# First FFN layer of a graph-attention and expert kernel: float32r halves instead of scaled float16 halves

### Which function is being tuned?

```python
x = x + gnn(layernorm(x), adj, W, a, ln_g, ln_b, W1, b1, W2, b2, W3, b3, 64)
x = x + ffn(layernorm(x), Wr, br, W1, b1, g1, be1, m1, v1, W2, b2, ..., Wo, bo)

def ffn(x, ...):                            # x: 8 batches, 2048 positions, 128
    w = softmax(mean(x, axis=0) @ Wr + br)  # one weight per position and expert (8 experts)
    h = relu(bn(einsum('bfd,edh->bfeh', x, W1) + b1, g1, be1, m1, v1))
    h = relu(bn(einsum('bfeh,ehk->bfek', h, W2) + b2, g2, be2, m2, v2))
    y = einsum('bfeh,ehd->bfed', h, Wo) + bo
    return einsum('bfed,fe->bfd', y, w)
```

### What was edited?

The first layer's weights arrive as they are used, not turned, so neither scales nor turns are left. ScalarE copies them into float32r high halves, and GpSimd subtracts these from the weights for the low halves, behind the additions xb.0 and xb.1 in its list. x_hi and x_lo are float32r too. L1 keeps its three passes, its operands are float32r.

```diff
-        e1t = sb("e1t", [P, NE, P])
-        e1_abs = sb("e1_abs", [P, NE, P], BF16)
-        sums1 = sb("sums1", [P, NE])
-        u1_col = sb("u1_col", [P, NE])
-        s1u_col = sb("s1u_col", [P, NE])
-        e1_hi = sb("e1_hi", [P, NE, P], F16)
-        e1_lo = sb("e1_lo", [P, NE, P], F16)
+        e1 = sb("e1", [P, NE, P])
+        e1_hi = sb("e1_hi", [P, NE, P], F32R)
+        e1_lo = sb("e1_lo", [P, NE, P], F32R)
...
-        x_hi = sbs(2, "x_hi", [P, N], F16)
-        x_lo = sbs(2, "x_lo", [P, N], F16)
+        x_hi = sbs(2, "x_hi", [P, N], F32R)
+        x_lo = sbs(2, "x_lo", [P, N], F32R)
...
-                if name == "e1_turn":
...
-                    for e in range(NE // 2):
-                        mm = pe.transpose(E1_PSUM[i][:, e, :], half_of(e1t, i)[:, e, :], ident[:, :])
-                    mm.then_inc(s.e1_turned, 1)
...
-                if name == "e1_abs":
+                if name == "e1_hi":
                     act.wait_ge(s.e1_landed, 16)
-                    for e in range(NE):
-                        done = act.activation(e1_abs[:, e, :], e1t[:, e, :], ACT.Abs, accum_out=sums1[:, e:e + 1])
-                    done.then_inc(s.e1_summed, 1)
-                if name == "e1_cols":
...
-                if name == "e1_hi":
-                    act.wait_ge(s.e1_turned, i + 1)
-                    act.activation(half_of(e1_hi, i), E1_PSUM[i], ACT.Copy).then_inc(s.e1_hi_ready, 1)
+                    act.activation(half_of(e1_hi, i), half_of(e1, i), ACT.Copy).then_inc(s.e1_hi_ready, 1)
                 if name == "h1":
...
-                                   scale=s1u_col[:, e:e + 1]).then_inc(s.h1_ready, 1)
+                                   scale=s_col[:, 0, e:e + 1]).then_inc(s.h1_ready, 1)
...
-                    dve.tensor_tensor(x_lo[g % 2][:, :], bank("c", g)[:, :], x_hi[g % 2][:, :], ALU.subtract
+                    dve.tensor_tensor(x_lo[g % 2][:, :], bank("c", g)[:, :], x_hi[g % 2][:, :].bitcast(F32), ALU.subtract
...
-                if name == "scales1":
...
-                if name == "e1_lo":
-                    dve.wait_ge(s.e1_hi_ready, i + 1)
-                    dve.tensor_tensor(half_of(e1_lo, i), E1_PSUM[i], half_of(e1_hi, i), ALU.subtract).then_inc(s.e1_lo_ready, 1)
...
+                if name == "e1_lo":
+                    pool.wait_ge(s.e1_hi_ready, i + 1)
+                    pool.tensor_tensor(half_of(e1_lo, i), half_of(e1, i), half_of(e1_hi, i).bitcast(F32), ALU.subtract
+                                       ).then_inc(s.e1_lo_ready, 1)
...
 PE_ORDER = order("""
...
-    zmix.0 warm.6 mlp2.0 turn.1 warm.4 turn.2 zmlp.0 mix.1 mix.2 e1_turn.0 mlp1.1 zmix.1 e1_turn.1 mlp1.2 mlp2.1
+    zmix.0 warm.6 mlp2.0 turn.1 warm.4 turn.2 zmlp.0 mix.1 mix.2 mlp1.1 zmix.1 mlp1.2 mlp2.1
...
 ACT_ORDER = order("""
-    w_copy fx.0 exp.0 fx.1 e1_abs wa_copy fx.2 mix.0 exp.1 lin1.0 exp.2 lin2.0 e1_cols.0 mix.1 e1_cols.1 mix.2
-    lin1.1 e1_hi.0 lin1.2 lin2.1 e1_hi.1 xt.0 lin2.2 h1.0 h1.1 ex.0 h2_relu.0 h1.2 rw_t.0 h2_relu.1 h1.3 h1.4
+    w_copy fx.0 exp.0 fx.1 e1_hi.0 e1_hi.1 wa_copy fx.2 mix.0 exp.1 lin1.0 exp.2 lin2.0 mix.1 mix.2
+    lin1.1 lin1.2 lin2.1 xt.0 lin2.2 h1.0 h1.1 ex.0 h2_relu.0 h1.2 rw_t.0 h2_relu.1 h1.3 h1.4
...
 DVE_ORDER = order("""
...
-    fleaky.2 bn2 weigh.2 leaky1.0 probs.1 scales1 probs.2 leaky2.0 pt.1 pt.2 stats_z.0 gain.0 x1.0 stats_c.0
-    leaky1.1 e1_lo.0 x1n.0 leaky1.2 leaky2.1 e1_lo.1 x_lo.0 feat.0 leaky2.2 stats_z.1 logit.0 gain.1 rw.0 xw.3
+    fleaky.2 bn2 weigh.2 leaky1.0 probs.1 probs.2 leaky2.0 pt.1 pt.2 stats_z.0 gain.0 x1.0 stats_c.0
+    leaky1.1 x1n.0 leaky1.2 leaky2.1 x_lo.0 feat.0 leaky2.2 stats_z.1 logit.0 gain.1 rw.0 xw.3
...
 POOL_ORDER = order("""
-    consts rstd_a.0 bn_rstd rstd_a.1 rstd_a.2 xb.0 xb.1 rstd_b.0 rstd_c.0 rstd_b.1 rstd_c.1 xb.2 rstd_b.2 rstd_a.3
+    consts rstd_a.0 bn_rstd rstd_a.1 rstd_a.2 xb.0 xb.1 e1_lo.0 e1_lo.1 rstd_b.0 rstd_c.0 rstd_b.1 rstd_c.1 xb.2 rstd_b.2 rstd_a.3
...
-        "e1t": flat_experts(ffn["W1"], (2, 0, 1)),
+        "e1": flat_experts(ffn["W1"], (1, 0, 2)),
```

More of the change, by code:

```diff
@@ L11 @@
 BF16 = mybir.dt.bfloat16
+F32R = mybir.dt.float32r
 CORES = 8
@@ L38 @@
 PACK_FIRST = PACK["bn"].stop
-RANGE_1 = 2.0 ** -5
 BIAS_ON_PE = ()
@@ L100, in __init__ @@
         self.wa_ready = new("wa_ready")
-        self.e1_scaled = new("e1_scaled")
-        self.e1_turned = new("e1_turned")
         self.e1_hi_ready = new("e1_hi_ready")
@@ L117, in __init__ @@
         self.ex_done = new("ex_done")
-        self.e1_summed = new("e1_summed")
-        self.u1_ready = new("u1_ready")
-        self.s1u_ready = new("s1u_ready")
         self.t_ready = new("t_ready")
@@ L150, in __init__ @@
         self.s_ready = new("s_ready")
-        self.iu1_ready = new("iu1_ready")
         self.bn_var = new("bn_var")
@@ L161, in __init__, with build @@
         self.halves_zero = new("halves_zero")
-def build(nc, tok, pack, rows, e1t_in, e2_in, eo_in, out):
+def build(nc, tok, pack, rows, e1_in, e2_in, eo_in, out):
     with ExitStack() as ctx:
@@ L281, in build @@
         WA_PSUM, W_PSUM, WARM_PSUM = Z1[:, 0, 3 * P:4 * P], Z1[:, 0, 0:2 * P + 1], Y[:, :]
-        E1_PSUM = [Z1[:, 1 - h, :].rearrange("p (e h) -> p e h", h=P) for h in range(2)]
         def bank(kind, g):
@@ L297, in per_chunk @@
             return row.unsqueeze(1).broadcast_to([1, GB, P])
-        def per_unit(col):
-            return col.unsqueeze(2).broadcast_to([P, NE, P])
         def by_chunk(t):
@@ L319, in _ @@
             sp.dma_start(tok_in[1][:, :], tok[1]).then_inc(s.tok1_landed, 16)
-            sp.dma_start(flat(e1t), e1t_in).then_inc(s.e1_landed, 16)
+            sp.dma_start(flat(e1), e1_in).then_inc(s.e1_landed, 16)
             sp.dma_start(flat(e2), e2_in).then_inc(s.e2_landed, 16)
@@ L582, in stage @@
                     if i == 0:
-                        act.wait_ge(s.s1u_ready, 1)
+                        act.wait_ge(s.s_ready, 1)
                         act.wait_ge(s.t_ready, 1)
```

### Where does the old version spend its time?

One profiled execution on the slowest core, in us unless ns is written; L12 is line 12 of the kernel. 1 busy time (PEld: TensorE's weight loads), 2 busy tenths in 40 slices (PEclk: granted clock), 3 DMA queues, 4 the chain that ended last, 5 costly groups with the idle time before them and its releaser, 6 DMA issues.

```text
span 134.2 us, 1818 instructions; the slowest of 8 cores (130.8 to 134.2 us)
## 1 busy us (share of the span) xinstructions
PE 128.0 (95%) x531; PEld 66.9 (50%) x532; DVE 83.9 (63%) x285; ACT 82.3 (61%) x184; POOL 27.2 (20%) x33
## 2 busy tenths in 40 slices
PE   5899999899999999999999999999999999999990
PEld 1674694396466444444356634374354444444430
DVE  1938599999899979759917361089685440073242
ACT  3114845837547889678886887256784661875440
POOL 3033826002403074060032300003300000300030
PEclk9999999999999999999999999999999999999998
DMA  4999400000000000000001100000001000020002
GB/s 108 229 287 312 142 0 7 0 0 0 0 0 0 0 2 5 0 0 0 0 0 40 43 0 0 0 0 2 0 5 73 2 5 0 0 78 0 0 0 78
DMA packets 2041, 4.76 MB, mean 35 GB/s; under 512 B 232, under 2 KB 488, under 8 KB 2032
## 3 DMA queue, kind: packets, MB, share of 16 engines
q1 hardware_dynamic: 2016, 4.64, 11.5%
q10 hardware_dynamic: 16, 0.02, 0.1%
HBM read 3.61 MB, written 1.05 MB: 35 GB/s over the span
## 4 chain that ended last, share of the span: by engine, by line
PE 85%; DVE 9%; DMA 2%; issue 1%; POOL 1%; DVEq 0%
PE Y L489 21%; PE Z L480 21%; PE Y L361 6%; PE Z L466 6%; PE Z L467 5%; PE Z L470 5%; PE F L392 2%; PE F L409 2%; DMA packed<-in_pack_dram 2%; PE F L356 2%; PE F L404 2%; PE F L445 1%; PE F L350 1%; PE F L416 1%; PE F L440 1%
## 5 line engine op out<-in xcount | busy, mean ns | idle before, releaser
L480 PE MATMUL Z<-h,e 128*128 128x512 f32 x64 | 32.6, 595 | 0.0
L489 PE MATMUL Y<-h,eo 128*128 128x512 f32 x64 | 31.7, 598 | 0.0
L595 ACT ACTIVATE h_relu<-Z,t_col,s_col 128x512 f32<-128x512 f32 x32 | 24.3, 772 | 7.8 <-PE Z L480 6.5
L588 ACT ACTIVATE h<-Z,t_col,s1u_col 128x512 f32<-128x512 f32 x32 | 24.2, 772 | 6.7 <-PE Z L470 6.7
L809 DVE TENSOR_TENSOR h<-h_relu,route 128x512 f32<-128x512 f32 x32 | 21.1, 687 | 9.8 <-ACT h_relu L595 6.5
L480 PEld LDWEIGHTS Z<-h,e 128*128 128x128 f32 x64 | 11.8, 190 | 8.6 <-issue 6.2
L489 PEld LDWEIGHTS Y<-h,eo 128*128 128x128 f32 x64 | 11.4, 190 | 9.1 <-issue 6.5
L361 PE MATMUL Y<-steady 128*128 128x512 bf16 x36 | 12.5, 499 | 1.5 <-DVE steady L792 1.5
L852 POOL TENSOR_TENSOR residual<-residual,y_bias 128x512 f32<-128x512 f32 x4 | 5.1, 1268 | 36.0 <-ACT residual L550 36.0
L466 PE MATMUL Z<-x_hi,e_hi 128*128 128x512 f16 x32 | 12.2, 382 | 0.0
L467 PE MATMUL Z<-x_hi,e_lo 128*128 128x512 f16 x32 | 12.1, 379 | 0.0
(11 more groups left out here) (161 smaller groups left out, 188.6 us busy)
## 6 DMA issues: line engine op xcount, KB each, us to landing
tok_in<-in_tok_dram SPq DMA_DIRECT2D x3, 384.0 KB, 9.2
out_dram<-out_sb SPq DMA_DIRECT2D x4, 256.0 KB, 2.0
e1t<-in_e1t_dram SPq DMA_DIRECT2D x1, 512.0 KB, 7.2
e<-in_e_dram SPq DMA_DIRECT2D x1, 512.0 KB, 8.5
eo<-in_eo_dram SPq DMA_DIRECT2D x1, 512.0 KB, 10.8
packed<-in_pack_dram SPq DMA_DIRECT2D x1, 265.0 KB, 4.7
tok_in<-in_tok_dram SPq DMA_DIRECT2D x1, 256.0 KB, 3.0
packed<-in_pack_dram SPq DMA_DIRECT2D x1, 168.5 KB, 2.7
```

The source lines that it names most:

```text
L480: pe.matmul(Z2[:, i % 2, :], e2[:, e, :], h1[d][:, :], start=True, stop=True).then_inc(s.z2_done, 1)
L489: pe.matmul(Y[:, :], eo[:, e, :], h2[d][:, :], start=(e == 0), stop=(e == NE - 1)).then_inc(s.y_done, 1)
L588: act.activation(h1[d][:, :], Z1[:, i % 2, :], ACT.Relu, bias=t_col[:, 0, e:e + 1], scale=s1u_col[:, e:e + 1]).then_inc(s.h1_ready, 1)
L595: act.activation(h2_relu[i % RELU_DEPTH][:, :], Z2[:, i % 2, :], ACT.Relu, bias=t_col[:, 1, e:e + 1], scale=s_col[:, 1, e:e + 1]).then_inc ...
```

### How long did it take before?

| what | value |
|---|---|
| time, median of 3 runs | 135.9 us (135.53 to 136.29) |
| span of the profiled execution, slowest core | 134.2 us (all cores: 130.8 to 134.2 us) |
| busy: TensorE matmuls, VectorE, ScalarE, GpSimd | 128.0, 83.9, 82.3, 27.2 us |
| TensorE busy, 20 to 30 us, 30 to 36 us | 9.30 of 10, 5.71 of 6 us |
| TensorE busy, 36 to 120 us | 84.0 of 84 us |
| VectorE busy, 20 to 30 us, 30 to 42 us | 9.54 of 10, 11.22 of 12 us |
| GpSimd busy, 20 to 30 us | 2.35 of 10 us |
| granted clock, mean over the span | 0.997 |

### What was predicted before the run?

TensorE, busy without a gap from about 36 us, bounds the end, with the first layer's start hanging on VectorE; 1.4 - 0.35 - 0.1, near 0.9 us, on 135.9 gives 136.8 us, range 135.0 to 139.0.

### What happened to the run time?

Slower: a run takes 4.3% more time than it did.

The changed kernel takes 141.64 us (141.57 to 141.95) where the kernel before took 136.06 us beside it: a ratio of 1.0426 (1.0392 to 1.0459), 5.6 us slower.

The account below looks back on a forecast made before the run.

Parts of the forecast that it names:

- its 0.9 us: Net delay at the end of the kernel: 1.4 us held, less 0.35 and 0.1 us saved on VectorE, near 0.9 us later.
- GpSimd would hold VectorE in front of the first group's leaky step: The two new GpSimd subtractions, from 22.35 to about 24.9 us, meet VectorE's chain work and delay it by 1.4 us.
- The rival: VectorE slips between GpSimd's operations, losing 0.3 us; later groups start 0.9 us sooner: 135.0 us; faster had chance 0.22.
- carried the delay on to the end as it was: From the first layer's start to the end: TensorE is full, so the net 0.9 us passes through whole.
- a float32r pass keeps the pitch of a float16 pass: First layer: 512-column passes still start 0.22 us apart, so 96 passes cost nothing more.
- a doubling: First layer: twice the pitch makes 96 passes add 21 us; that and anything like it got one chance in ten.
- taking the scale arithmetic off VectorE saves 0.35 us: On VectorE, the next reciprocal is no longer delayed from 25.10 to 25.45 us, saving 0.35 us.
- the sums and scalings on ScalarE and the turns on TensorE would bring nothing: ScalarE waits for others there and the turns run after the chain has passed to VectorE; no saving counted.
- taking the two subtractions off VectorE saves 0.1 us: They leave VectorE late, where x_lo needs ScalarE's copy anyway, so only 0.1 us is saved.
- nothing behind absorbs a shift: Behind the first layer's start TensorE is full, so the net 0.9 us later reaches the end.

### Why was the prediction wrong?

The main cause: the kernel became 5.6 us slower, and some 3.5 us of that come from the place of the two subtractions on GpSimd, where they hold VectorE, and through it TensorE. With these back on VectorE alone the changed kernel took 138.44 us instead of 141.64, 2.1 us over the kernel before in place of 5.6. These 2.1 us are the float32r type: put into the kernel before by itself, it took 138.49 us against 136.35. The direction of the prediction came true, but its 0.9 us had no term for two of the three costs.

- **That GpSimd would hold VectorE in front of the first group's leaky step (an elementwise step on VectorE that TensorE's next product waits for): right, its size too small.** The prediction said 1.4 us; the chain shows 1.95 us. Both operations in the way stood for nearly the length of a subtraction: an addition of 16 columns 1.19 us instead of 0.17, a multiplication of 256 columns 1.38 instead of 0.42. The rival, that VectorE slips in between GpSimd's two operations and loses 0.3 us, had the gap right and not the loss: one operation of 0.15 us slipped in, and the next was held again. The Trainium skill, page "SBUF — State Buffer", section "Who interferes with whom", says that a VectorE instruction with two SBUF inputs contends with a GpSimd instruction that reads SBUF; both held operations have two SBUF inputs, and the trace agrees here. Beside a power on GpSimd it does not: there a multiplication with two SBUF inputs took its usual 0.44 us.
- **What TensorE does with the delay was left out.** The prediction carried the delay on to the end as it was. But TensorE stood idle for 2.6 us, after which its clock was 1.2 GHz from about 28 to 31 us, so that the stretch from the leaky step to the statistics took 6.23 us. With 11 filling products in the gap and VectorE held as long, it took 4.56 us, and the kernel 140.55 us, 1.1 us less. This second half of the GpSimd cost, 1.67 us on the chain, is nearly as large as the first and had no term in the sum.
- **That a float32r pass keeps the pitch of a float16 pass (the time from the start of one to the start of the next): wrong.** The pitch in a row is 0.23 us in place of 0.22, and the first of three, which often follows a float32 product, holds 0.28 us of the chain on average in place of 0.24; 96 passes hold 23.78 us of the chain against 21.79. The step was named as one that no row showed, and the only failure of it that was priced was a doubling, not the 9% that it came to. The load of 128 by 128 weights takes 189 ns against 98 ns for float16. The Trainium skill, page "TensorE: Matmul & The Clock Gate", section "Weight-path perf modes — Fast Weight Load (FWL) and DoubleRow", says that the fast weight load is on for 128 weights of a type other than FP32.
- **That taking the scale arithmetic off VectorE saves 0.35 us: right within 0.1 us.** With the subtractions on VectorE the stretch from the leaky step to the statistics is 4.55 us against 4.83 before, 0.28 us less. That the sums and scalings on ScalarE and the turns on TensorE would bring nothing held too: float32r with all of them took 138.49 us, without them and without the scale arithmetic 138.44; a saving of 0.28 us is too small to show between these.
- **That taking the two subtractions off VectorE saves 0.1 us: not seen.** From the statistics to the first pass of L1, where VectorE did them, it is 10.76 us before and 10.77 us after, and with them back on VectorE 10.77 us again.
- **That nothing behind absorbs a shift: right.** The stretch of 10.77 us up to the first pass came no shorter, and TensorE is full from 42 to 120 us.

The sum by what the chains showed, in span of the slowest core: 1.95 held + 1.67 clock - 0.28 scales + 1.99 passes = 5.3 us. Of the 5.9 us of span a further 0.32 us were there before any of this began, 0.25 of them in the first transfer; the remaining 0.2 to 0.3 us are not assigned.

### What carries over to other kernels?

Work on GpSimd is not free because GpSimd is idle: in these runs VectorE operations with two SBUF inputs were held beside GpSimd's additions and subtractions, so look at what VectorE does in that very window, and whether it is on the path. Not tried was a later place for the two subtractions on GpSimd; in the kernel before it stands idle for 7.6 us up to 29.98 us, and L1 needs the low halves only at 39.16 us. Where a delay leaves TensorE idle, as for 2.6 us here, price it twice, as the wait (1.95 us) and as what the clock does after it (1.67 us); 11 products on constants in the gap gave 1.1 us of time back. Where a change swaps the type of 96 passes on a full TensorE, each nanosecond of pitch is a tenth of a microsecond of time.

### What did the runs show of the hardware?

- A GpSimd operation of about 1.25 us on two SBUF inputs held VectorE operations of 16 and of 256 columns, one after the other: one short VectorE operation (0.15 us) got in between, and then the next waited for the whole second GpSimd operation. Later in the changed kernel a multiplication of 512 columns took 1.32 us beside an addition of 1.09 us on GpSimd, where the same line takes 0.68 us alone. Not every GpSimd operation does this. Beside a power of 4 columns that takes 1.01 us, a multiplication with two SBUF inputs was not held, as the timeline of the changed kernel shows:

```profile
19.53 1.01 POOL L800 TENSOR_TENSOR rstd_a<-ve_a,neg_half 128x4 f32<-128x4 f32 x1 [2.97 <-DVE ve_a L577]
19.56 0.44 DVE L619 TENSOR_TENSOR scores<-tok_in,factor 128x256 f32<-128x256 f32 x1
```

- The clock after an idle gap differed by core: 2.70 us of idle kept the clock at 1.00 on one core while 2.39 us of nearly the same work was followed by 0.89 between 20 and 36 us on another, and so were 2.70 us on a third. In the profiled execution of the changed kernel, after 2.61 us of idle on the slowest core, the clock fell on all eight cores.
- float32r products of 512 columns follow each other at 0.23 us, near float16's 0.22 and far from the 0.86 us of the whole float32 products beside them on the chain.
